# Row norms from centred rows: eight tails regrouped over VectorE, ScalarE, GpSimd and TensorE

## The diff under test

The rows of the input are centred once, and their means are kept and added back at the end. The weights and biases of the blocks' last projections are centred along their rows too, so the rows that run through keep a mean of nearly zero and no later norm subtracts one, apart from the tails of the first attention block and of the first expert block, which stay as they were, and the last norm. Biases are added by a matmul of one row of ones into the same bank. ScalarE makes the inverse root as exp(-0.5 ln(v + eps)). VectorE multiplies and adds in one instruction, and GpSimd writes the normalised rows.

```diff
...
+                log_exp(c, act)
+                act.wait_ge(const_ready, 1)
+                for g in range(G):
+                    inverse_roots(c, act, g, g, c.MS[:, g, :, 1])
+                    if g:
+                        copy_nt(c, act, 0, g - 1, c.NT[0], c.PS[7])
+                copy_nt(c, act, 0, G - 1, c.NT[0], c.PS[7])
...
+                nc.gpsimd.memset(c.EPS[:, :], 1e-5).then_inc(const_ready, 1)
                 nc.gpsimd.memset(c.ZERO[:, :], 0.0)
-                nc.gpsimd.memset(c.MHALF[:, :], -0.5).then_inc(const_ready, 1)
-                pool.wait_ge(const_ready, 1)
-                pool_tails(c, pool, 1, 0, 0)
+                nc.gpsimd.memset(c.MHALF[:, :], -0.5)
+                for g in range(G):
+                    pool.wait_ge(x_centred, g + 1)
+                    scaled_rows(c, pool, g, g, g)
...
+                    gs = slice(GT * g, GT * g + GT)
                     v.wait_ge(x_loaded[g], 16)
-                    if g >= 2:
-                        v.wait_ge(c.xs_ready, g - 1)
-                    statistics(c, v, c.X[:, GT * g:GT * g + GT, :], slot(0, g))
-                c.n_var, c.n_front = G, G
+                    spread(c, v, c.X[:, gs, :], g, g).then_inc(c.spread_ready, 1)
+                    v.wait_ge(c.spread_ready, g + 1)
+                    nc.vector.tensor_copy(c.M0[:, gs], c.MS[:, g, :, 0])
+                    for j in range(GT):
+                        x = c.X[:, GT * g + j, :]
+                        last = nc.vector.tensor_scalar(x, x, c.MS[:, g, j, 0:1], None, ALU.subtract)
+                    last.then_inc(x_centred, 1)
...
+                pool.wait_ge(block_sums, 1)
+                nc.gpsimd.tensor_scalar(WMEAN[:, :], WMEAN[:, :], 1.0 / D, None, ALU.mult).then_inc(block_means, 1)
+                pool.wait_ge(block_means, 1)
+                nc.gpsimd.tensor_tensor(blocks, blocks, WMEAN[:, :].unsqueeze(2).to_broadcast([P, CENTRED, D]), ALU.subtract)
                 pool_tails(c, pool, 3, nv0, base)
...
+                v.wait_ge(c.rest_loaded, 32)
+                nc.vector.reduce_sum(WMEAN[:, :], blocks, axis=AX.X).then_inc(block_sums, 1)
                 v.wait_ge(exp_done, NT_TILES)
...
-def project_tail(c, name, products, bias, nt_out, scale=None, front=None):
+def log_exp(c, act):
+    c.nc.scalar.preload_act_table_set("natural_log_exp_and_others")
+def inverse_roots(c, act, n, sl, source, bias=True):
+    act.wait_ge(c.spread_ready, c.n_spread + n + 1)
+    c.nc.scalar.activation(c.LV[:, sl, :], source, ACT.Ln, bias=c.EPS[:, 0:1] if bias else 0.0).then_inc(c.log_ready, 1)
+    act.wait_ge(c.log_ready, c.n_spread + n + 1)
+    c.nc.scalar.activation(c.RS[:, sl, :], c.LV[:, sl, :], ACT.Exp, scale=-0.5).then_inc(c.root_ready, 1)
+def spread(c, v, tiles, sl, n):
+    if n >= 2:
+        v.wait_ge(c.spread_ready, c.n_spread + n - 1)
+    for j in range(GT):
+        last = c.nc.vector.bn_stats(c.SUMS[:, n % 2, j, :], tiles[:, j, :])
+    c.dve.link(v, last)
+    for j in range(GT):
+        last = c.nc.vector.bn_aggr(c.MS[:, sl, j, :], c.SUMS[:, n % 2, j, :])
+    return last
+REQUESTS = [(g, p) for step in range(G + 1) for g, p in ((step, 0), (step - 1, 1)) if 0 <= g < G]
+def copy_nt(c, act, base, g, nt, bank):
+    act.wait_ge(c.xs_transposed, base + g + 1)
+    c.nc.scalar.activation(nt[:, GW * g:GW * g + GW], bank[:, :], ACT.Copy).then_inc(c.nt_ready, 1)
+def scaled_rows(c, pool, n, g, sl):
+    gs = slice(GT * g, GT * g + GT)
+    pool.wait_ge(c.root_ready, c.n_spread + n + 1)
+    c.nc.gpsimd.tensor_tensor(c.XN[:, gs, :], c.X[:, gs, :], c.RS[:, sl, :].unsqueeze(2).to_broadcast([P, GT, D]),
+                              ALU.mult).then_inc(c.xs_ready, 1)
+def start_bias(c, bank, name):
+    c.nc.tensor.matmul(bank[:, :].rearrange("p (t d) -> p t d", t=GT), c.w("ones", rows=1),
+                       c.w(name, rows=1).unsqueeze(1).to_broadcast([1, GT, D]), start=True, stop=False, skip_group_check=True)
+def project_tail(c, name, products, nt_out, floor=None, front=None):
     nc, w, PS = c.nc, c.w, c.PS
-    base, nv0 = c.n_front, c.n_var
+    base = c.n_front
     with ExitStack() as ctx:
-        Y = ctx.enter_context(nc.sbuf_tensor(name + "_Y", [P, 2, GT, D], F32))
         y_made = ctx.enter_context(signal(c, name + "_y_made"))
-        y_read = ctx.enter_context(signal(c, name + "_y_read"))
+        x_added = ctx.enter_context(signal(c, name + "_x_added"))
+        VF = ctx.enter_context(nc.sbuf_tensor(name + "_VF", [P, G, GT], F32))
         in_bank = lambda g: PS[g][:, :].rearrange("p (t d) -> p t d", t=GT)
-        made = in_bank if not bias and scale is None else lambda g: Y[:, g % 2, :, :]
+        number = {gp: n for n, gp in enumerate(REQUESTS)}
+        slot_of = lambda g, p: G * p + g
         with nc.Block() as block:
...
             @block.scalar
             def _(act):
-                act_tails(c, act, 2, nv0, base, made, nt_out, PS[7])
-                if front:
-                    for g in range(G):
-                        front.scalar(act, g, base)
+                log_exp(c, act)
+                for n, (g, p) in enumerate(REQUESTS):
+                    sl = slot_of(g, p)
+                    if floor is not None and p == 0:
+                        inverse_roots(c, act, n, sl, VF[:, g, :], bias=False)
+                    else:
+                        inverse_roots(c, act, n, sl, c.MS[:, sl, :, 1])
+                    if p == 1 and g:
+                        copy_nt(c, act, base, g - 1, nt_out, PS[7])
+                        if front:
+                            front.scalar(act, g - 1, base)
+                copy_nt(c, act, base, G - 1, nt_out, PS[7])
             @block.gpsimd
             def _(pool):
-                pool_tails(c, pool, 2, nv0, base)
-                if front:
-                    for g in range(G):
-                        front.gpsimd(pool, g)
+                for g in range(G):
+                    scaled_rows(c, pool, number[g, 1], g, slot_of(g, 1))
+                    if front and g >= 2:
+                        front.gpsimd(pool, g - 2)
             @block.vector
             def _(v):
-                def make(g):
-                    v.wait_ge(y_made, g + 1)
-                    if not bias and scale is None:
-                        return made(g)
-                    out, YG = in_bank(g), made(g)
-                    if bias:
-                        ins = nc.vector.tensor_tensor(YG, out, rep(w(bias), GT), ALU.add)
-                    else:
-                        ins = nc.vector.tensor_tensor(YG, out, scale[:, GT * g:GT * g + GT].unsqueeze(2)
-                                                      .to_broadcast([P, GT, D]), ALU.mult)
-                    ins.then_inc(y_read, 1)
-                    v.wait_ge(y_read, g + 1)
-                    return YG
-                tails(c, v, make)
+                for n, (g, p) in enumerate(REQUESTS):
+                    sl = slot_of(g, p)
+                    if p == 0:
+                        v.wait_ge(y_made, g + 1)
+                        last = spread(c, v, in_bank(g), sl, n)
+                        if floor is not None:
+                            c.dve.link(v, last)
+                            last = nc.vector.scalar_tensor_tensor(VF[:, g, :], floor[:, GT * g:GT * g + GT], 1e-5,
+                                                                  c.MS[:, sl, :, 1], ALU.mult, ALU.add)
+                        last.then_inc(c.spread_ready, 1)
+                        continue
+                    v.wait_ge(c.root_ready, c.n_spread + number[g, 0] + 1)
+                    for j in range(GT):
+                        x = c.X[:, GT * g + j, :]
+                        last = nc.vector.scalar_tensor_tensor(x, in_bank(g)[:, j, :], c.RS[:, slot_of(g, 0), j:j + 1], x,
+                                                              ALU.mult, ALU.add)
+                    last.then_inc(x_added, 1)
+                    v.wait_ge(x_added, g + 1)
+                    spread(c, v, c.X[:, GT * g:GT * g + GT, :], sl, n).then_inc(c.spread_ready, 1)
+        c.n_spread += len(REQUESTS)
+        c.n_front += G
...
+            start_bias(c, bank, "fbias")
             for j in range(GT):
                 t = GT * g + j
                 last = nc.tensor.matmul(bank[:, P * j:P * j + P], c.NT[1][:, P * t:P * t + P], M[:, :],
-                                        start=True, stop=True)
+                                        start=False, stop=True, skip_group_check=True)
             return last
-        project_tail(c, "f0", products, "fbias", c.NT[0], front=front)
+        project_tail(c, "f0", products, c.NT[0], front=front)
...
                     nc.scalar.activation(LN[:, :], EX[:, :], ACT.Ln, bias=1.0).then_inc(soft_ready, 1)
+                    front.scalar(act, G - 1, c.n_front - G)
...
-                    pool.wait_ge(rr_in, 1)
-                    gt(RR[:, :], SS[:, :], c.MHALF[:, 0:NT_TILES], ALU.pow).then_inc(rr_ready, 1)
...
```

(96 more changed lines are left out.)

## What the kernel has to compute

```
x = x + _layernorm(_L0_attn_ref(_layernorm(x), ...))
x = x + _layernorm(_L0_ffn_ref(_layernorm(x), w_freq_real, w_freq_imag, bias))
x = x + _layernorm(_L1_attn_ref(_layernorm(x), ...))   # last steps: y = y / rms * norm_weight; y @ W_out
x = x + _layernorm(_L1_ffn_ref(_layernorm(x), ...))
x = x + _layernorm(_L2_attn_ref(_layernorm(x), ...))   # last step: r * wkv @ W_output.T
x = x + _layernorm(_L2_ffn_ref(_layernorm(x), ...))    # last step: h @ W2 + b2
x = x + _layernorm(_L3_attn_ref(_layernorm(x), ...))   # last step: out @ Wo.T + bo
x = x + _layernorm(_L3_ffn_ref(_layernorm(x), ...))
```

## The kernel as it stood

| what | value |
|---|---|
| median of 3 runs | 1012.74 us |
| lowest and highest run | 1009.22 and 1016.6 us |
| the profiled execution's own time | 1007.96 us |
| its span in the trace | 1006.1 us |
| busy share of TensorE (matmul) | 58% |
| busy share of VectorE | 59% |
| busy share of ScalarE | 38% |
| busy share of GpSimd | 42% |
| mean granted TensorE clock | 0.767 |

### One profiled run, no edit

The page is one execution under the profiler, slowest core; times in us unless marked ns, Lnnn a source line. Parts: engine busy times, 40 slices in busy tenths (PEclk is TensorE's granted clock), DMA queues, the critical chain, the costliest instruction groups (busy, mean ns, idle before and its releaser), DMA issues. The chain is left out here.

```text
span 1006.1 us, 12036 instructions
## 1 busy us (share of the span) xinstructions
PE 579.5 (58%) x3286; PEld 464.1 (46%) x3287; DVE 590.3 (59%) x1846; ACT 385.6 (38%) x1050; POOL 422.4 (42%) x472
## 2 busy tenths in 40 slices
PE   1960447489954208572164036759973432999965
PEld 0420344377743107461031033647753322899965
DVE  2489356599954406354859971529997447344423
ACT  3565467444425005352621036431113411455522
POOL 2005345287733235363512020259972112676621
PEclk9985557799985558796578557969996555899987
DMA  5700000000000049792000000000000100999924
GB/s 212 183 1 0 1 0 1 0 1 2 1 2 1 16 119 282 239 313 86 0 0 0 0 1 0 1 0 1 1 1 0 43 0 26 345 332 322 317 98 123
DMA packets 48290, 77.23 MB, mean 77 GB/s; under 512 B 5416, under 2 KB 29488, under 8 KB 48096
## 3 DMA queue, kind: packets, MB, share of 16 engines
q1 hardware_dynamic: 43088, 61.44, 19.5%
q0 software_dynamic: 4848, 10.75, 3.3%
q10 hardware_dynamic: 288, 4.28, 1.1%
HBM read 61.58 MB, written 14.87 MB: 76 GB/s over the span
## 5 line engine op out<-in xcount | busy, mean ns | idle before, releaser
L221 POOL TENSOR_TENSOR RSTD<-VPE,MHALF 128x4 f32<-128x4 f32 x72 | 82.0, 1139 | 282.4 <-DVE VPE L175 282.4
L257 PE MATMUL PS<-W,XNW 128*128 128x128 f32 x128 | 34.0, 419 | 188.2 <-ACT XNW L242 102.9
L257 PEld LDWEIGHTS PS<-W,XNW 128*128 128x128 f32 x128 | 22.4, 212 | 197.3 <-ACT XNW L242 186.0
L2020 DVE SCALAR_TENSOR_TENSOR x_GG<-PS,x_W,x_GE 128x128 f32<-128x128 f32 x156 | 43.9, 344 | 67.5 <-ACT x_GE L1986 67.5
L1942 PE MATMUL PS<-x_XT,x_W 128*128 128x128 f32 x624 | 78.8, 282 | 0.0
L1942 PEld LDWEIGHTS PS<-x_XT,x_W 128*128 128x128 f32 x624 | 75.6, 198 | 0.0
L242 ACT ACTIVATE XNW<-X,NMR,RSTD 128x128 f32<-128x128 f32 x128 | 52.7, 482 | 37.9 <-POOL NMR L223 37.9
L1986 ACT ACTIVATE x_GE<-PS,x_W 128x128 f32<-128x128 f32 x156 | 44.5, 368 | 50.5 <-PE PS L1942 50.5
L1700 POOL TENSOR_TENSOR h_PR<-h_QK 128x1024 f32<-128x1024 f32 x32 | 61.0, 1928 | 6.6 <-ACT h_QK L1671 6.6
L1640 PE MATMUL PS<-h_PR,W 128*128 128x256 f32 x256 | 61.4, 394 | 1.3 <-POOL h_PR L1700 1.3
L1640 PEld LDWEIGHTS PS<-h_PR,W 128*128 128x128 f32 x256 | 47.8, 194 | 14.8 <-POOL h_PR L1700 5.2
(11 more groups left out here) (392 smaller groups left out, 1726.8 us busy)
## 6 DMA issues: line engine op xcount, KB each, us to landing
x_W<-in_l3w SPq DMA_DIRECT2D x39, 512.0 KB, 4.5
m_WE<-in_l1w SPq DMA_DIRECT2D x46, 321.0 KB, 4.2
x_W<-in_l3w SPq DMA_DIRECT2D x39, 260.0 KB, 6.2
W<-in_pack ACTq DMA_DIRECT2D x1, 3603.5 KB
b_rows<-ZERO SPq DMA_DIRECT2D x1, 2967.0 KB, 18.1
m_XB<-b_rows SPq DMA_DIRECT2D x23, 129.0 KB, 4.0
x_YR<-y_rows SPq DMA_DIRECT2D x8, 256.0 KB, 5.0
s_rows<-ZERO SPq DMA_DIRECT2D x1, 1518.0 KB, 8.3
```

Of the source, the lines that this page charges most:

```text
L221: c.nc.gpsimd.tensor_tensor(c.RSTD[:, sl, :], c.VPE[:, sl, :], c.MHALF[:, 0:GT], ALU.pow).then_inc(c.rstd_ready, 1)
L257: last = c.nc.tensor.transpose(bank[:, P * j:P * j + P], c.XN[:, GT * g + j, :], c.w("ident"))
L2020: nc.vector.scalar_tensor_tensor(GG[i % 2][:, k, :], x1_bank[i % 2][:, NSL * k:NSL * k + NSL], W2[i % NB][:, KC * D + k:KC * D + k + 1], G ...
```

## Expected

It took the five shared tails as bound by chains of crossings between engines, with VectorE setting the pace after the change. Savings per tail, loads and last norm, less 4 us, came to about 27 us: 986 us, range 973 to 1000.

## On the chip

Run time went down by 2.6%.

| | before | after |
|---|---|---|
| median | 1011.71 us (4 runs) | 985.09 us (4 runs) |
| lowest to highest | 1009.22 to 1016.6 | 983.99 to 990.99 |
| span of the profiled execution | 1006.1 us | 982.2 us |
| mean granted TensorE clock | 0.767 | 0.773 |

The ratio is 0.9743, with a 95% interval of 0.9689 to 0.9797: the kernel is faster. The forecast was 986 us.

A forecast was written before the change was run, and what follows sets the result against it.

The forecast's parts named there:

- The pace of VectorE, 3.5 us per group: Shared tails: VectorE sets the pace, statistics 0.87 + 0.38 and multiply-adds about 1.0 us, 14 us for four groups.
- The tail behind the scan, about 9 us with the power ahead of it: Tail at 294 us: 20 us in place of 28.5, plus 1.3 from the power over 16 numbers before it.
- The waits for the fourth products: Tail at 294 us: 2 us of waiting for the fourth group's products, which still come after the first transposes.
- the end (3.5): End of the tail at 294 us: about 4 us for roots, GpSimd's rows at 1.4, transposes and copy.
- Two table loads of 1.28 us: Next to the scan's logarithm: two table loads of 1.28 us may go.
- The three tails with short products should give 5 to 6 each, since bias matmuls lengthen two of them: Three of the five shared tails: 5 to 6 us saved in each, with bias matmuls in two.
- The tail with long products, about 3 us: Shared tail with a product over 512 channels: about 3 us saved, being partly bound by TensorE.
- Loads 1, last norm 1: Loads and the last norm: 1 us saved in each.
- 4 us off for contention and the centring: 4 us deducted: GpSimd and VectorE running against each other, centring weights before the first attention tail, last block's four mean additions.
- The way to a slower kernel, a table load between every logarithm and exponential: 48 roots, two 1.28 us loads each: ScalarE sets the pace, about 1028 us; chance of slower by over 1%: 0.05.

## Looking back

### Why the prediction came out right, and which step of it did not

The time was forecast as 986 us and measured as 985.1, against 1011.7 before. That the sum held to 1 us is luck: one of its steps was well off, and others made up for it. On the profiled executions, where the parts are read, the gain is 23.9 us, and the forecast had about 27.

The main cause, as measured: the tails of five blocks, each a chain of small steps between engines, became shorter, from 152.8 to 133.6 us together, which is 19.2 of the 23.9 us of the profiled spans. (A tail runs from the first matmul of a block's last projection to the end of ScalarE's last copy.) Two groups of edits share it. With the power put back on GpSimd and everything else as changed, the kernel took 1004.9 us and the tails 146.0; with only the roots moved to ScalarE in the old kernel, 995.9 us and 142.7. So the roots are worth 10.1 to 12.4 us of the tails; of the 12.4, about 1.6 are a dip of TensorE's clock in one tail, which another kernel with the roots on ScalarE has too. The dropped shift and activations, the fused multiply-add and the rows written by GpSimd, net of the new bias matmuls, are worth 6.8 to 9.1 together; no run parts them further.

- **The pace of VectorE, 3.5 us per group: right where no bias is made.** In the short tail without one, a group follows the next after 3.5 us, and VectorE waits 1.1 us for the fourth group's products, where the forecast had 2. That tail gave 6.0 us, where 5 to 6 were forecast.
- **The tail behind the scan, about 9 us with the power ahead of it: nearly right.** The forecast's own terms add up to 9.8: 28.5 less 20, and 1.3 for the power. The tail gave 6.5 us, 22.0 from VectorE's first instruction in place of 28.5. The 2.0 us too many have no term in the forecast: VectorE also waits 1.1 us for the second group's products, and four small instructions that make the term under the root take 1.0 us together. The waits for the fourth products (1.8 us) and the end (3.5) came out as forecast, as 2 and 4. Ahead of the tail another 1.6 us are gone, 1.4 of them where the power was. Two table loads of 1.28 us are gone too, but little of that is left: a cast on VectorE takes 1.29 us beside GpSimd in place of 0.22, and ScalarE begins the scan's sine 32.2 us after the tail before it, where it was 32.6. (With only the roots moved in the old kernel, the same loads are gone and it is 30.9.) The Trainium skill, "ScalarE: Activation LUTs", section "Table sets: the hidden batching unit", names one set that holds both exponential and logarithm; the trace agrees, with 0.26 us for each and no load between them.
- **"The three tails with short products should give 5 to 6 each, since bias matmuls lengthen two of them": this step failed.** It named the bias matmuls and put no price on them. The two tails gave 1.4 and 0.6 us. Without any bias the kernel took 971.1 us, 12 to 14 less, and these two tails 21.6 and 21.5 us in place of 28.2 and 28.1. A bias of one row and 512 columns took 2.0 us, as long as the four 128-column products behind it. It also kept TensorE's clock down: granted 0.50, the level of 1.2 GHz, over all first three groups of both tails. With the same columns over 128 rows the clock rose to 1.00, that of 2.4 GHz, in the second group of the last of these tails, and the two tails took 25.6 and 24.7 us: by these differences 2.6 and 3.4 us of the loss are the clock and 4.0 and 3.2 the columns. That kernel took 982.6 us, too close to 985.1 for a verdict on the whole time.
- **The tail with long products, about 3 us: too small.** It gave 4.6 in spite of its bias, which cost only 1.1 us per group there, the clock being 1.00; in the kernel without biases the tail was 8.1 us shorter than before.
- **Loads 1, last norm 1: the sum right, the terms not.** The loads gave 2.4 us. The last norm gave nothing: 13.25 us before, 13.45 after, from its first statistics to VectorE's last sum.
- **4 us off for contention and the centring: about right.** The first attention block is 2.9 us longer. A product of 16 columns on VectorE took 2.38 us, while GpSimd subtracted the means of the weights; without the centring it took 0.17 and the block 86.1 us in place of 88.6. The Trainium skill, "Advanced Engine Details and Errata", section "GPSIMD Details" under "Miscellaneous Facts", says that GpSimd shares interfaces to on-chip memory with VectorE and conflicts with those of its instructions that have two inputs there or run in a mode that uses two ports. The trace agrees for the first: the product has two such inputs, and statistics beside GpSimd's rows kept their 0.87 us. The cast that was held has one input; no run here shows in which mode it ran.
- **The way to a slower kernel, a table load between every logarithm and exponential:** it did not come. The whole kernel has 13 table loads, where it had 9; each changed tail loads one, for 1.28 us, while TensorE makes the first products.

So the short tails with a bias were forecast some 9 us too good, and the long tail, the loads and 3.2 us in the two expert blocks made up for most of that. The last are within what these blocks vary by between kernels that are equal there, and are not claimed as a gain.

### What to carry to other kernels

In a chain that crosses engines, count the crossings and the slow small operation in each: a power over four numbers on GpSimd, 1.14 us each, was worth more than half of what the tails gave (10.1 to 12.4 of 19.2 us). When an addition is moved into a matmul, price it by its columns (512 columns cost as much as four products of 128 here, with one row as with 128), and read the clock that is granted around it. Work moved to an engine that is idle can still stop its neighbour: see which of the neighbour's instructions run beside it.

### What the runs showed of the hardware that was not expected

With TensorE busy without a break from 743.3 to 751.3 us, bias matmuls over one row alternating with full products, the granted clock stayed at 0.50. So it did over the first three groups of both short tails with a bias in all three profiled kernels with one-row biases. With the same matmuls over 128 rows it was 0.50 up to 746.9 us, in the second group, and 1.00 from 747.2 us on. The Trainium skill, "TensorE: Matmul & The Clock Gate", Part 1, says that the gate follows how busy the engine has been recently. By busy time alone the two kernels would not differ here; the measurement decides. In the tail with long products the clock was 1.00 when it began, and with one-row biases among them it stayed there from 613 to 634 us, at 1.1 us a bias. That is no rule: in the kernels with the power back on GpSimd and without the centring of the weights, which have the same biases, it fell to 0.50 in this tail shortly after the first of them, at 626.5 and 616.9 us, and rose again during the products of the first group. What decides it is open.

VectorE's small product of 16 columns was held for 2.2 us by one GpSimd instruction, a multiply-add over four columns (0.16 us elsewhere) for 0.3 us and a cast of 128 columns, with a single input, for 1.1 us; all three ended within 0.1 us of it. The multiply-adds that read one input from the matmul's bank kept 1.09 us beside GpSimd's rows.
